# A fused Perceiver layer: in each attention slot the values are projected and copied before the keys

**Profiler page.** How to read it: one execution, slowest core, us unless ns; L and a number is a source line. 1 busy time by engine, 2 the same in 40 slices (tenths; PEclk the granted TensorE clock), 3 DMA queues, 4 the chain that set the end, 5 groups by cost and what they waited for, 6 DMA issues and landing times. The chain is left out here.

```text
span 1269.1 us, 31210 instructions
## 1 busy us (share of the span) xinstructions
PE 1122.2 (88%) x10990; PEld 925.0 (73%) x10990; DVE 694.7 (55%) x1909; ACT 619.5 (49%) x1210; POOL 410.5 (32%) x437
## 2 busy tenths in 40 slices
PE   2589999989989999998998999972889499999997
PEld 1568888878878888887887888752345387777775
DVE  6455555555645554655555555536748664444444
ACT  1336766756656665666665667661220132222221
POOL 4332242242241440422422423011247334333331
PEclk9979999999999999999999999996786689999999
DMA  5111131130230320320312302004000011111110
GB/s 158 40 53 49 31 80 50 32 81 15 67 80 2 80 67 15 80 61 22 79 31 51 79 3 53 2 2 143 0 1 2 1 39 44 43 37 49 38 37 33
DMA packets 34283, 58.04 MB, mean 46 GB/s; under 512 B 3889, under 2 KB 28465, under 8 KB 34145
## 3 DMA queue, kind: packets, MB, share of 16 engines
q1 hardware_dynamic: 34144, 56.17, 16.4%
HBM read 55.11 MB, written 1.05 MB: 44 GB/s over the span
## 5 line engine op out<-in xcount | busy, mean ns | idle before, releaser
L525 PE MATMUL turned<-ident_f,probs 128*128 128x128 f32 (+1 forms) x1664 | 237.9, 282 | 28.7 <-ACT probs_t L629 12.4
L687 DVE CUSTOM_DVE_ANT_0 probs<-scores,mask 128x384 f32<-128x384 f32 (+1 forms) x384 | 200.2, 571 | 103.8 <-PE scores L507 57.3
L525 PEld LDWEIGHTS turned<-ident_f,probs 128*128 128x128 f32 (+1 forms) x1664 | 187.6, 143 | 60.5 <-issue 40.6
L620 ACT ACTIVATE probs<-probs,neg_max 128x1601 f32<-128x1601 f32 x128 | 208.5, 1629 | 34.5 <-DVE neg_max L695 34.5
L465 POOL TENSOR_TENSOR out_masked<-out_copied,group 128x512 f32<-128x512 f32 x32 | 33.3, 1040 | 470.9 <-ACT out_copied L636 470.9
L629 ACT ACTIVATE probs_t<-turned 128x512 f32<-128x512 f32 (+1 forms) x384 | 171.1, 483 | 28.6 <-PE turned L525 28.5
L1216 PE MATMUL turned<-x_high,wgu_parts 128*128 128x512 f32 x400 | 127.5, 400 | 0.8 <-PEq L800 0.6
L148 POOL TENSOR_TENSOR ctx_parts<-ctx_raw,ctx_parts 128x768 fp32r<-128x768 f32 x64 | 114.8, 1794 | 5.1
L701 DVE COPY probs_t<-turned 128x512 f32<-128x512 f32 x128 | 88.4, 690 | 37.3 <-PE turned L525 36.6
L174 PE MATMUL kv_proj<-ctx_parts,w_kv 128*128 128x384 f32 x384 | 89.3, 371 | 2.7 <-ACT qt_all L377 2.7
L507 PE MATMUL scores<-keys_hi,queries 32*128 32x384 f32 (+1 forms) x768 | 87.4, 402 | 4.4 <-DVE neg_max_chunks L687 2.5
(11 more groups left out here) (314 smaller groups left out, 2099.6 us busy)
## 6 DMA issues: line engine op xcount, KB each, us to landing
ctx_raw<-in_ctx_t SPq DMA_DIRECT2D x48, 384.0 KB, 3.4
mask<-in_mask SPq DMA_DIRECT2D x32, 400.2 KB, 6.1
ctx_raw<-in_ctx_t SPq DMA_DIRECT2D x16, 450.0 KB, 3.9
wgu<-in_w_gu SPq DMA_DIRECT2D x25, 256.0 KB, 2.6
wdn<-in_w_dn SPq DMA_DIRECT2D x25, 128.0 KB, 2.5
o_all<-in_x SPq DMA_DIRECT2D x1, 1024.0 KB, 5.8
xb_ret_v<-in_x SPq DMA_DIRECT2D x1, 1024.0 KB, 6.2
wr<-in_w_qkvg SPq DMA_DIRECT2D x1, 1024.0 KB, 7.4
```

What stands on the lines that cost most here:

```text
L525: mm = pe.transpose(bank_t[g % 2][0:rows, q * P:(q + 1) * P], sm[(u // 4) % 2][u % 4][:, lt * P:lt * P + rows], ident_f[:, :])
L620: act.activation(sm[m][j][:, :], sm[m][j][:, :], ACT.Exp, bias=nmin[:, m, j:j + 1], scale=-1.0, accum_out=sums[s][:, 4 * m + j:4 * m + j + ...
L687: dve.tensor_tensor_reduce(out=sm[m][j][:, CO[c]:CO[c] + CH[c]], in0=bank_4[j][:, 0:CH[c]], in1=mk[s][:, CO[c]:CO[c] + CH[c]], scale=-1.0, ...
```

**Starting point.**

| what | value |
|---|---|
| median of 3 runs | 1269.55 us (1265.5 to 1277.77) |
| time of the profiled execution | 1270.88 us |
| span of the profile | 1269.1 us |
| mean granted clock of TensorE | 0.943 of full speed |
| TensorE matmuls, busy | 1122.2 us, 88% |
| vector engine, busy | 694.7 us, 55% |
| scalar engine, busy | 619.5 us, 49% |
| GpSimd, busy | 410.5 us, 32% |
| `pv` (L548), first and last start | 95.2 and 858.0 us |
| L548 idle before, until DVE keys_lo L210 | 28.6 us, 46 times |

**Computes.**

```python
def _L0_xattn_ref(x, cond, mask, wq, bq, wk, bk, wv, bv, wo, bo):
    q = _w8a8_linear(x, wq, bq).reshape(B, N, H, D).transpose(0, 2, 1, 3)
    k = (cond @ wk.T + bk).reshape(B, L, H, D).transpose(0, 2, 1, 3)
    v = (cond @ wv.T + bv).reshape(B, L, H, D).transpose(0, 2, 1, 3)
    scores = jnp.einsum('bhnd,bhld->bhnl', q, k) * inv_sqrt_d + mask[:, None]
    attn = jax.nn.softmax(scores, axis=-1)
    o = jnp.einsum('bhnl,bhld->bhnd', attn, v)
    o = o.transpose(0, 2, 1, 3).reshape(B, N, C)
    return _w8a8_linear(o, wo, bo)

x = x + _L0_xattn_ref(_layernorm(x, axis=-1), ctx_2048, mask, wq, bq, wk, bk, wv, bv, wo, bo)
x = x + _L0_attn_ref(_layernorm(x, axis=-1), ...)
x = x + _L0_ffn_ref(_layernorm(x, axis=-1), ...)
```

**Modification.** In every slot that has values, TensorE projects the values ahead of the keys, and the scalar engine copies the values ahead of the high keys. The waits of each piece move with it. Nothing else is changed; the vector engine's program is the same.

```diff
@@ tensor engine
                         turn(i, u, 0)
                         turn(i, u, 1)
+                        if valued:
+                            if first and u == 1:
+                                pe.wait_ge(s_klo, 9)
+                            after(pe, s_oc, n - 1)
+                            values(pe, u % PAIRS - 1, bank_v[(u + 1) % 2])
                         if project:
                             if u % PAIRS == 1:
                                 after(pe, s_oc, n - 2)
...
                             keys(pe, 2 * i + (h + 2) // 2, 4 * (h % 2) + j, bank_v[u % 2])
-                        if valued:
-                            if first and u == 1:
-                                pe.wait_ge(s_klo, 9)
-                            after(pe, s_oc, n - 1)
-                            values(pe, u % PAIRS - 1, bank_v[(u + 1) % 2])
                         turn(i, u, 2)
                         turn(i, u, 3)
@@ scalar engine
                         turned_out(i, u, 0)
                         if late:
                             exp(i, u + 1)
+                        if valued:
+                            values_out(act, 1 - u // PAIRS, u % PAIRS - 1, VN * (b + 1) + u % PAIRS, bank_v[(u + 1) % 2])
                         if project:
                             keys_high(act, 4 * (h % 2) + j, 9 + n, bank_v[u % 2])
-                        if valued:
-                            values_out(act, 1 - u // PAIRS, u % PAIRS - 1, VN * (b + 1) + u % PAIRS, bank_v[(u + 1) % 2])
                         turned_out(i, u, 2)
                         turned_out(i, u, 3)
```

**Outcome.** Slower: a run takes 1.2% more time than it did.

| | before | after |
|---|---|---|
| median time, us | 1272.19 (4 runs) | 1287.43 (4 runs) |
| lowest to highest | 1265.5 to 1277.77 | 1281.24 to 1290.36 |
| ratio, with its 95% interval | | 1.0117 (1.0077 to 1.0157) |
| profiled execution: its time, its span | 1270.88, 1269.1 | 1285.03, 1283.2 |
| first and last start of the multiply by the values (L548) | 95.2 and 858.0 | 95.8 and 872.4 |

The kernel became 15 us slower. (The fourth run of the kernel before moved its median from 1269.55 to 1272.19.) In the profiled pair, whose spans are 14.1 us apart, nearly all of it lies between the first and the last multiply by the values, that is in the attention loop: 762.8 us before, 776.6 after, and what follows the loop takes as long as it did.

The account below looks back on a forecast made before the run. TensorE sets the pace in the attention loop, but its multiply by the values waits for the low keys. 0.7 + 1.0 - 0.35 = 1.35 us an item, fifteen items, 20 us on 1269.55: 1289 us, 1276 to 1298 eight times in ten.

Parts of the forecast that it names:

- Nothing absorbs the delay: Attention loop: added waits reach the total in full, 1.35 us for an item, 20 us for fifteen items.
- Four ordinary slots: Slots 2, 3, 6, 7 of each item: the multiply by the values waits for late low keys, 0.7 us together.
- The fourth and eighth slots: Slots with a late exponential: the values' copy delays the high keys by 0.58 and 0.36 plus little, 1.0 us together.
- The fifth slot: Token matmuls waited 0.33 us for the values' copy; that copy is now early, giving back 0.35 us an item.
- The sum: Per item in the attention loop: 0.7 + 1.0 - 0.35 = 1.35 us; fifteen items, 20 us.
- The way to the other side: Ordinary slots' keys in time, earlier values and shorter token wait repay late-exponential slots: about 1268 us; no separate chance given.

**Why the prediction was right.**

The prediction said 1289 us for a reordering that removes no work, because the product of probabilities and values goes into the bank that held the slot's keys and so has to wait for the low keys, which now come last. The time was 1287.43 us, against 1272.19 before. The main cause is that wait: with the order of after and the low keys' pass cut from 0.62 to 0.28 us the kernel took 1266.97 us, and with the order of before and the same short pass 1266.01 (medians whose single runs scatter by 5 to 12 us). The time from one multiply by the values to the next, read from the traces, repeats far better: with the full pass the new order adds 0.75 us for an item, with the short one 0.03.

**"Nothing absorbs the delay, since every later step of TensorE hangs on the multiply and the other engines have idle time" held in the main.** The loop grew by 13.8 us in the profiled pair and the part behind it by nothing (411.1 and 410.8 us). But two slots of an item, the fourth and the eighth, do absorb 0.10 us each of the delay of the slot before them, as told below.

**Four ordinary slots, forecast at 0.2 us and, where the scores before the multiply are of the wide chunk (450 columns, not 384), 0.1 each:** they became 0.20, 0.11, 0.18 and 0.10 us longer, 0.59 together against 0.7 forecast. Here the order of TensorE alone is enough: with only that order changed these slots took the same 5.95 to 5.97 us. With only the scalar engine's order changed they took 6.45, since that engine then waited for the values while the keys lay ready.

**The fourth and eighth slots were mis-sized.** The prediction put the whole duration of the values' copy in front of the high keys, 0.58 and 0.36 plus a little, 1.0 together; they grew by 0.38 and 0.16, 0.54 together. Two things were left out. Copies that follow each other on the scalar engine overlap: the next began 0.47 us after the start of a copy of 0.57, and 0.27 after one of 0.36. And these slots do not begin where they did: their exponential waits for masks that follow the scores of the slot before, not its multiply, and since that multiply is itself 0.1 late, the exponential is 0.10 early against it (it starts 2.84 us after the multiply's start, 2.94 before). With only TensorE's order changed this shows alone: the eighth slot became 0.10 us shorter. A third thing hid behind the copy: in the fourth slot the keys' product, now second, itself ends after the exponential. With only TensorE's order changed that slot grew by 0.22 us, so the copy, which the prediction blamed for all of it, adds only 0.16.

**The fifth slot, forecast to give back 0.35:** it gave back 0.38. With the new order in that slot alone the kernel took 1267.31 us against 1273.78 beside it, a ratio of 0.9956 (0.9941 to 0.9972): 15 times 0.38 is 5.7 us, and 6.5 were measured.

**The sum:** 0.59 + 0.54 - 0.38 = 0.75 us for an item where 1.35 was forecast, 11 us and not 20 for the fifteen items. The rest of the 13.8 us of the profiled pair, 2.6 us, lies in the slots behind the jumps back of the loop, which the prediction had not looked at. So part of the closeness of 1289 to 1287.43 is luck. The forecast added 20 us where the medians differ by 15.2, and it added them to 1269.55, the median of three runs, where four runs gave 1272.19: 2.6 of the 4.8 us too many are hidden by that. Of the 15.2 us the slots account for about 11; the other 4, the slots behind the jumps among them, are not explained, and scatter alone could make them, since the ratio's interval runs from 10 to 20 us.

**The way to the other side**, in which ordinary slots would still have their keys in time, failed by 0.1 to 0.2 us a slot, no more. With the low keys' pass cut to 0.28 us it came true: there those slots took 5.75 to 5.86 us, as before.

**What to carry to other kernels.**

In this kernel two producers share an engine; it paid to put first the one whose chain of consumers is longer up to the next thing that the limiting engine waits for. The keys need two passes on two engines (0.58 and 0.62 us) before their bank is free, the values one copy; a reordering without any change in work cost 1.2%. Judge it slot by slot, since the same swap was worth 0.4 us in the one slot where the values' bank was wanted first, and taking only that part made the kernel 0.44% faster. A copy put in front of another on the same engine costs the distance between their starts, not its duration (0.47 us and not 0.57), and only from when the second one's input is there; and a slot whose start is itself delayed hides part of a wait.

**What the runs showed of the hardware that was not expected.**

The jump back of the loop of two items costs 3.9 to 5.4 us each time. In the slot behind it TensorE is idle for 3 us with nothing in the profile to wait for, and then runs at half its clock. The kernel after, windows of the trace around one such jump, in each its length, the busy time of TensorE, its weight loads, DVE, ACT and GpSimd, the granted clock, and the busy share and GB/s of the DMA engines:

```profile
268.00:278.00 10.00, 9.06 (x103) 7.63 (x105) 5.13 (x14) 7.08 (x15) 4.94 (x5) 1.00 0.71 183
278.00:282.00 4.00, 0.96 (x27) 0.70 (x21) 1.71 (x8) 1.89 (x3) 2.59 (x4) 0.86 0.39 102
282.00:284.00 2.00, 2.00 (x9) 2.00 (x10) 0.00 (x0) 0.60 (x1) 0.00 (x0) 0.50 0.06 17
...
288.00:298.00 10.00, 9.88 (x124) 8.96 (x121) 5.92 (x19) 7.15 (x13) 1.77 (x2) 1.00 0.01 2
```

And its timeline there:

```profile
281.96 1.97 PE L525 MATMUL turned<-ident_f,probs 128*128 128x128 f32 x8 [3.04 <-issue]
```

The clock goes from 1.00 (2.4 GHz) to 0.50 (1.2 GHz) within the pause, and eight turns take 1.97 us instead of 1.09. The first slot of an item takes 4.95 us elsewhere and 8.84 to 10.36 behind the five jumps, together 21.5 us more in the kernel before, 24.1 in the kernel after, and 20.6 to 23.5 in the five other kernels that were traced, with no order that follows the change: the lowest was the slowest kernel, with only the scalar engine's order changed (1322.36 us). With one trace each it cannot be said whether the 2.6 us between before and after are more than scatter. The Trainium skill, "Runtime: NRT & Kernel Launch", section "Instruction fetch mechanics", says that a taken branch whose target is outside the loaded instruction pages must wait for a fetch. The 3.04 us of idle time put down to issue fit that; no run here shows the cause.
